# Per-slot semaphores, no range check on subject numbers, and TensorE's waits for copies by sample

**Trace summary.** One profiled execution on the slowest core, in us unless ns is written; L12 is line 12 of the kernel. 1 busy time (PEld: TensorE's weight loads), 2 busy tenths in 40 slices (PEclk: granted clock), 3 DMA queues, 4 the chain that ended last, 5 costly groups with the idle time before them and its releaser, 6 DMA issues.

```text
span 322.7 us, 3936 instructions
## 1 busy us (share of the span) xinstructions
PE 246.9 (77%) x1088; PEld 119.6 (37%) x1088; DVE 160.5 (50%) x131; ACT 133.8 (41%) x132; POOL 55.1 (17%) x140
## 2 busy tenths in 40 slices
PE   3289999999988786678786888666799686986500
PEld 3244444444444443334333434333344242542200
DVE  0417677677675265653355464446517366363600
ACT  1016466566664243444244443435506244242400
POOL 5032122122121011111111111111102011000000
PEclk9969999999999799999798899999959799798955
DMA  7999999999999999999999999999999999999995
GB/s 285 430 419 420 401 426 430 423 429 430 423 430 429 424 432 427 424 432 427 426 431 428 426 430 428 425 430 429 424 431 429 426 429 429 426 430 428 427 430 216
DMA packets 17559, 134.80 MB, mean 418 GB/s; under 512 B 1041, under 2 KB 1042, under 8 KB 1170
## 3 DMA queue, kind: packets, MB, share of 16 engines
q1 hardware_dynamic: 8848, 67.64, 50.1%
q10 hardware_dynamic: 8706, 67.11, 49.1%
HBM read 67.63 MB, written 67.11 MB: 418 GB/s over the span
## 4 chain that ended last, share of the span: by engine, by line
DMA 42%; PE 41%; issue 5%; DVE 4%; POOL 1%; ACT 1%; DVEq 1%; POOLq 0%; ACTq 0%; SPq 0%
PE products L165 39%; DMA out<-ring 28%; DMA ring<-x 13%; DVE ring L193 3%; PE products L144 2%; ACT ring L208 1%; POOL pick L105 1%; DVEq L44 1%; DVE table L180 1%; POOLq L124 0%; POOL selected L129 0%; ACTq L216 0%; POOL ones L98 0%; DVE pick L176 0%; DVEq L187 0%
## 5 line engine op out<-in xcount | busy, mean ns | idle before, releaser
L165 PE MATMUL products<-ring,selected 64*128 64x512 f32 x1024 | 241.3, 626 | 51.0 <-DVE ring L193 35.3
L193 DVE COPY ring<-products 64x1024 f32<-64x1024 f32 x128 | 156.4, 1222 | 134.6 <-PE products L165 132.7
L208 ACT COPY ring<-products 64x1024 f32<-64x1024 f32 x128 | 128.7, 1005 | 165.0 <-PE products L165 163.4
L165 PEld LDWEIGHTS products<-ring,selected 64*128 64x128 f32 x1024 | 114.9, 198 | 177.0 <-issue 127.7
L129 POOL COPY selected<-table 64x256 f32 x128 | 50.7, 396 | 228.3 <-PE products L165 185.5
L144 PE MATMUL products<-loaded,pick 32*128 32x256 f32 x64 | 5.5, 515 | 4.9 <-DVE pick L176 4.9
L208 ACT ACT_TABLE_LOAD x4 | 5.1, 1283 | 6.0 <-DVE ring L193 2.9
L144 PEld LDWEIGHTS products<-loaded,pick 32*128 32x128 f32 x64 | 4.8, 268 | 5.2 <-POOL pick L105 4.8
L180 DVE TENSOR_TENSOR table<-products,unit 128x1024 f32<-128x1024 f32 x2 | 3.7, 1927 | 5.8 <-PE products L144 5.8
L105 POOL TENSOR_SCALAR_AFFINE_SELECT pick<-ones 32x512 f32<-32x512 f32 x4 | 2.6, 658 | 0.3
L176 DVE COPY pick<-pick 128x512 f32<-128x512 f32 x1 | 0.4, 427 | 4.3 <-POOL pick L105 4.3
## 6 DMA issues: line engine op xcount, KB each, us to landing
ring<-x SPq DMA_DIRECT2D x32, 2048.0 KB, 21.9
out<-ring ACTq DMA_DIRECT2D x32, 2048.0 KB, 43.8
loaded<-weights SPq DMA_DIRECT2D x1, 512.0 KB, 3.6
subject_row<-subjects ACTq DMA_DIRECT2D x1, 0.5 KB
```

The lines of the kernel that those rows point to most:

```text
L165: last = nc.tensor.matmul(products[:, b, g, n * BANK:(n + 1) * BANK], selected[part, k, e * mixed:(e + 1) * mixed], ring[part, s, e * time ...
L193: nc.vector.tensor_copy(ring[0:HALF, s, b * times:(b + 1) * times], products[b * HALF:(b + 1) * HALF, s % PSUM_BUFS, 0, :]).then_inc(even_ ...
L208: nc.scalar.copy(ring[HALF:channels, s, b * times:(b + 1) * times], products[b * HALF:(b + 1) * HALF, s % PSUM_BUFS, 1, :]).then_inc(odd_d ...
```

**Old kernel.**

| what | before |
|---|---|
| median of 3 runs | 324.7 us (324.68 to 325.45) |
| the profiled execution's own time | 324.61 us |
| its span | 322.7 us |
| TensorE matmul busy | 246.9 us (77%) |
| VectorE busy | 160.5 us (50%) |
| ScalarE busy | 133.8 us (41%) |
| GpSimd busy | 55.1 us (17%) |
| read and written in HBM | 67.63 and 67.11 MB, 418 GB/s over the span |
| a load of x, 2 MB, issue to landing | 21.9 us |
| a store, 2 MB, issue to landing | 43.8 us |

**Computes.**

```python
# x (128, 128, 1024) f32, subjects (128,) int, weights (8, 128, 128) f32
w = weights[subjects]
out = x + jnp.einsum('bct,bcd->bdt', x, w)
```

**Patch.** The semaphores `weights_selected`, `product_ready`, `even_drained` and `odd_drained` become lists with one semaphore for each of the 16 slots of a turn. A wait's threshold then depends on the turn alone, where it was computed from the tile number. What a slot's first use needs is given by increments of the last slots at the start. The subject number is read without a range check in the kernel. TensorE, which waited for both samples' copies before a tile's first matmul, now waits for the even sample's copies before its first matmul on the even sample, and for the odd sample's before the first on the odd one.

```diff
--- before.py
+++ after.py
@@ -18,9 +18,6 @@
 QUARTER = 32
 
 SIDE = 8
-
-DRAINED_FREE = 2 * PSUM_BUFS
-PRODUCT_FREE = SELECT_BUFS
 
 
 def subject_mix_kernel(nc: bass.Bass, x: bass.AP, subjects: bass.AP, weights: bass.AP, out: bass.AP):
@@ -70,12 +67,18 @@
         unit_ready = sem("unit_ready")
         weights_spread = sem("weights_spread")
         table_ready = sem("table_ready")
-        weights_selected = sem("weights_selected")
+        weights_selected = [sem(f"weights_selected{s}") for s in range(TILES_PER_TURN)]
         x_loaded = [sem(f"x_loaded{s}") for s in range(0, TILES_PER_TURN, SPAN)]
         stored = [sem(f"stored{s}") for s in range(0, TILES_PER_TURN, SPAN)]
-        product_ready = sem("product_ready")
-        even_drained = sem("even_drained")
-        odd_drained = sem("odd_drained")
+
+        product_ready = [sem(f"product_ready{s}") for s in range(TILES_PER_TURN)]
+        even_drained = [sem(f"even_drained{s}") for s in range(TILES_PER_TURN)]
+        odd_drained = [sem(f"odd_drained{s}") for s in range(TILES_PER_TURN)]
+
+        def ahead(s, buffers):
+
+
+            return int(s >= TILES_PER_TURN - buffers)
 
         block = ctx.enter_context(nc.Block())
 
@@ -121,17 +124,19 @@
                     tile = turn * TILES_PER_TURN + s
                     for g in range(2):
                         part = slice(g * HALF, (g + 1) * HALF)
-                        subject = pool.value_load(subject_row[0:1, bass.ds(2 * tile + g, 1)],
-                                                  min_val=0, max_val=n_subjects - 1)
+
+                        subject = pool.value_load(subject_row[0:1, bass.ds(2 * tile + g, 1)]).with_bounds(
+                            min_val=0, max_val=n_subjects - 1)
                         if g == 0:
 
-                            pool.wait_ge(product_ready, PRODUCT_FREE + tile - SELECT_BUFS + 1)
+                            pool.wait_ge(product_ready[(s - SELECT_BUFS) % TILES_PER_TURN], turn + 1)
                         nc.gpsimd.tensor_copy(selected[part, k:k + 1, :],
-                                              table[part, bass.ds(subject, 1), :]).then_inc(weights_selected, 1)
+                                              table[part, bass.ds(subject, 1), :]).then_inc(weights_selected[s], 1)
 
         @block.tensor
         def _(pe):
-            pe.sem_inc(product_ready, PRODUCT_FREE)
+            for s in range(TILES_PER_TURN - SELECT_BUFS, TILES_PER_TURN):
+                pe.sem_inc(product_ready[s], 1)
             pe.wait_ge(pick_ready, quarters)
             pe.wait_ge(pick_doubled, 1)
             pe.wait_ge(weights_loaded, DMA)
@@ -150,28 +155,29 @@
 
             with pe.Fori(0, turns) as turn:
                 for s in range(TILES_PER_TURN):
-                    tile = turn * TILES_PER_TURN + s
                     k, b = s % SELECT_BUFS, s % PSUM_BUFS
+                    last_user = (s - PSUM_BUFS) % TILES_PER_TURN
                     if s % SPAN == 0:
                         pe.wait_ge(x_loaded[s // SPAN], turn * DMA + DMA)
-                    pe.wait_ge(weights_selected, 2 * tile + 2)
-
-                    pe.wait_ge(even_drained, DRAINED_FREE + 2 * (tile - PSUM_BUFS) + 2)
-                    pe.wait_ge(odd_drained, DRAINED_FREE + 2 * (tile - PSUM_BUFS) + 2)
+                    pe.wait_ge(weights_selected[s], 2 * turn + 2)
                     for n in range(banks):
                         for e in range(2):
                             for g in range(2):
                                 part = slice(g * HALF, (g + 1) * HALF)
+                                if n == 0 and e == 0:
+
+                                    pe.wait_ge((even_drained, odd_drained)[g][last_user], 2 * turn + 2)
                                 last = nc.tensor.matmul(
                                     products[:, b, g, n * BANK:(n + 1) * BANK],
                                     selected[part, k, e * mixed:(e + 1) * mixed],
                                     ring[part, s, e * times + n * BANK:e * times + (n + 1) * BANK],
                                     start=(e == 0), stop=(e == 1))
-                    last.then_inc(product_ready, 1)
+                    last.then_inc(product_ready[s], 1)
 
         @block.vector
         def _(dve):
-            dve.sem_inc(even_drained, DRAINED_FREE)
+            for s in range(TILES_PER_TURN - PSUM_BUFS, TILES_PER_TURN):
+                dve.sem_inc(even_drained[s], 2)
             dve.wait_ge(pick_ready, quarters)
             nc.vector.tensor_copy(pick[:, :, :, 1, :], pick[:, :, :, 0, :]).then_inc(pick_doubled, 1)
             dve.wait_ge(unit_ready, 2)
@@ -186,32 +192,32 @@
 
             with dve.Fori(0, turns) as turn:
                 for s in range(TILES_PER_TURN):
-                    tile = turn * TILES_PER_TURN + s
-
-                    dve.wait_ge(product_ready, PRODUCT_FREE + tile + 1)
+
+                    dve.wait_ge(product_ready[s], turn + 1 + ahead(s, SELECT_BUFS))
                     for b in range(2):
                         nc.vector.tensor_copy(ring[0:HALF, s, b * times:(b + 1) * times],
                                               products[b * HALF:(b + 1) * HALF, s % PSUM_BUFS, 0, :]
-                                              ).then_inc(even_drained, 1)
+                                              ).then_inc(even_drained[s], 1)
 
         @block.scalar
         def _(act):
             act.dma_start(subject_row[:], subjects.rearrange("(a b) -> a b", a=1)).then_inc(subjects_loaded, DMA)
-            act.sem_inc(odd_drained, DRAINED_FREE)
+            for s in range(TILES_PER_TURN - PSUM_BUFS, TILES_PER_TURN):
+                act.sem_inc(odd_drained[s], 2)
 
             with act.Fori(0, turns) as turn:
                 for s in range(TILES_PER_TURN):
                     tile = turn * TILES_PER_TURN + s
 
-                    act.wait_ge(product_ready, PRODUCT_FREE + tile + 1)
+                    act.wait_ge(product_ready[s], turn + 1 + ahead(s, SELECT_BUFS))
                     for b in range(2):
                         nc.scalar.copy(ring[HALF:channels, s, b * times:(b + 1) * times],
                                        products[b * HALF:(b + 1) * HALF, s % PSUM_BUFS, 1, :]
-                                       ).then_inc(odd_drained, 1)
+                                       ).then_inc(odd_drained[s], 1)
                     if s % SPAN == SPAN - 1:
 
-                        act.wait_ge(odd_drained, DRAINED_FREE + 2 * tile + 2)
-                        act.wait_ge(even_drained, DRAINED_FREE + 2 * tile + 2)
+                        act.wait_ge(odd_drained[s], 2 * turn + 2 + 2 * ahead(s, PSUM_BUFS))
+                        act.wait_ge(even_drained[s], 2 * turn + 2 + 2 * ahead(s, PSUM_BUFS))
                         at = s - SPAN + 1
                         act.dma_start(out_rows[:, bass.ds(tile - SPAN + 1, SPAN), :],
                                       ring[:, at:s + 1]).then_inc(stored[s // SPAN], DMA)
```

**After the run.** New time over old: 0.9966, so close to no change.

The changed kernel takes 323.83 us (median of 8 runs, 323.66 to 324.45); the kernel before takes 324.69 us beside it (8 runs, 324.32 to 325.45). The ratio is 0.9966 with a 95% interval of 0.9955 to 0.9978, that is 0.7 to 1.5 us less. The change is slightly faster, and clear of the noise. The runs of each kernel fall into two groups some 0.7 us apart, and the profiled execution of the changed kernel, 324.45 us with a span of 322.8 us, is in its upper group (two of eight), that of the kernel before, 324.61 us, in its lower one. The median span of the eight is 322.15 us. The two pages, 322.7 and 322.8 us, therefore do not show the gain. It has to be read from all runs, which list time and span each.

A forecast was written before the change was run, and what follows sets the result against it. The prediction took the DMA engines to bound the kernel, with the same bytes after the change. Earlier stores and loads would only wait in the full queue, so the terms summed to 0 us from 324.7 us: 324.7 us, range 323.8 to 325.6.

The forecast's parts named there:

- the DMA engines bound the kernel: From 40 to 80 us: DMA engines busy at 1.01, moving 427 GB/s; they bind, not the waits.
- stores issued a few microseconds earlier only wait longer in the queue: After the last store's issue at 305.46 us: queue full until about 318 us, so earlier stores give nothing.
- a shorter way on GpSimd to the weights gives nothing: GpSimd without the range check: it waits 185.5 us for TensorE in total, so a shorter path gives nothing.
- priced the split waits at nothing: TensorE's waits: splitting may return a few of 35.3 us, but the full DMA queue leaves 0 us on the path.
- The step that failed: At the kernel's start and end: first loads, start and drain after 318 us stay untouched by the change.
- the sum of 0 us: On the whole path: all effects of the change together come to 0 us, from 324.7 us.
- 35.3 us of TensorE's waits as waits for VectorE's copies: On TensorE: 35.3 us spent waiting for VectorE's copies, of which the split waits may give back a few.
- The prediction's faster case: In the DMA traffic: a smoother mix of reads and writes, perhaps 1 us; faster by over 0.3% had chance 0.09.

The follow-up runs named there:

- the first run with loops: Kernel before plus two small hardware loops of satisfied waits, 200 turns each, one on SyncE and one on GpSimd; 432.89 us.

**Why the prediction was wrong.**

**The main cause.** The gain of about 0.9 us by the medians came with the register and check instructions that the change removed (571 fewer instructions run), and none of it came from TensorE's moved waits. It has two parts.

About 0.27 us lies outside the span. The kernel before still fetches one 8 KB packet of instructions after its span has ended, and the changed kernel does not; time less span was 1.94 us over 35 runs of the kernel before and 1.67 us over 8 of the changed one. In all eleven kernels that were timed, the eight that had the packet showed 1.91 to 2.09 us, and the three without it 1.67 to 1.71 us. When the changed kernel's programs for ScalarE and VectorE were padded to their old length, the packet and the time outside came back (2.09 us) and the span did not move.

The other 0.65 us lie inside the span (322.80 to 322.15 us). The runs put them on the range check (0.35 us, taken out alone) and the semaphores by slot (0.3 us, alone), not on the split waits (0.0 us). By what way these two shorten the span is open.

The Trainium skill says in "Runtime: NRT & Kernel Launch", section "Instruction fetch mechanics", that a sequencer fetches its next block of instructions by its own DMA queue while it runs the current one, in blocks of 16 KiB, and that the cost of crossing a block is mostly hidden. This case agrees that it goes over the DMA engines. The block on SyncE was smaller: 512 waits added to its program in a straight line brought four more packets of 8 KB, some 8 us apart, one for each 128 instructions. And the cost was not hidden at the end: the packet after the span went with 0.27 us more outside it, and the straight line on SyncE made the last store land 4.1 us later.

**What the prediction had right.** It said that the DMA engines bound the kernel, and that stores issued a few microseconds earlier only wait longer in the queue. Measured: with 427 GB/s in the saturated stretch in both kernels, the last store was issued 1.56 us earlier in the profiled run and the bulk of the transfers still ended near 318.4 us. It said that a shorter way on GpSimd to the weights gives nothing, since GpSimd waits for TensorE; that wait only grew, from 185.5 to 197.7 us. And it priced the split waits at nothing: alone they gave 324.69 against 324.72 us.

**The step that failed** is "the first loads, the start and the drain after 318 us are untouched", and so the sum of 0 us; the kernel gained 0.9 us. The step took the 16 DMA engines as one and asked only when they are full together. The end is set by the last of them, which works alone after the others: from 320 us the DMA share was 0.06, one in sixteen. What falls on that one engine counts in full, though it hardly shows in the mean rate. That small things do reach it was shown by 512 idle instructions added to SyncE's program after its last load. They were over at 307.0 us, the last store was issued at 305.14 us (305.46 us before), the bulk of the transfers ended as before, and yet the last store landed 4.1 us later. That the 0.65 us of the change itself came off this engine is argued from there and not shown, since the profiled execution of the changed kernel has a span of 322.8 us. The prediction also had no term for time outside the span, though the page and the time beside it (322.7 and 324.61 us) showed 1.9 us there, and 0.27 us of the gain lay in it.

**A smaller miss.** The prediction read 35.3 us of TensorE's waits as waits for VectorE's copies, of which a few might come back. They did not shrink when the waits were split (34.6 us), and with semaphores by slot they were put down to the loads instead (46.6 us in the changed kernel), while the idle time stayed at 51.0 and 52.5 us. They were waits for loads all along: from 116 us on TensorE started 0.34 us after a load had landed in the kernel before, whatever the wait was named after, and 0.04 us after it in the changed one, every 9.8 us in both, the time of one load and one store at 427 GB/s.

The prediction's faster case, a smoother mix of reads and writes worth 1 us, had about the right size by luck; the rate did not move: from 40 to 300 us 111.16 MB were moved before and 111.15 MB after, 111.18 MB with the range check alone out and 111.14 MB with the semaphores by slot alone, and 0.02 MB are 0.05 us.

**What stays open** is how the check and the slots shorten the span. One packet fewer of the instruction queue (two instead of three between 16 and 322 us) came with the check's removal, and 8 KB at a sixteenth of 428 GB/s are 0.31 us, close to the 0.35 us measured. But the slots gave 0.3 us with all three packets still there, so packets alone do not explain the span. The number of instructions run fits more of the runs: 256 fewer gave 0.35 us, 287 fewer gave 0.3 us, 315 fewer (the whole change with the check put back) gave 0.2 us, 571 fewer gave 0.65 us, 513 more on GpSimd delayed the last landing by 0.8 us, and about 1,500 more in loops on SyncE delayed it by 2.1 us after the late loads and one packet are taken off, all 0.6 to 1.6 ns each. The first four are differences of medians, of which the small ones are near the noise, and the last two are read from one profile each. The number does not fit 513 more in a straight line on SyncE, with 4.1 us, or 8 ns each. There new instructions were brought in, and that cost more than the loop did: from 280 to 300 us the rate was 425 GB/s with the straight line, 427 with the loop and 428 in the kernel before. The four packets' own time, 1.2 us, does not cover it. Another run with loops, on SyncE and GpSimd, says nothing on this, because its first loop lasted until 110 us and the DMA engines ran dry. Every timed run here also has its span recorded, so whether these 0.6 to 1.6 ns for each instruction run come from its recording can't be told from these runs.

**What to carry to other kernels.**

Where the DMA engines are full from start to end, look at the last microseconds of the DMA share: if one engine in sixteen finishes alone, a few packets or a few hundred instructions can move the end, though no engine waits for them; here 512 added waits that were over 15 us before the old end moved it by 4.1 us. A change of 0.3% can then come with the length and the number of instructions, as here, and not from the waits that it was about. Compare time less span over many runs as well as the span, and take the parts one by one. Before trusting the name of a wait on several semaphores, see whether the starts after it keep the pace of a transfer, and at what distance they follow its landing.

**What the runs showed of the hardware.**

- One DMA engine ended some 3 us behind the bulk (near 318.4 and 321.8 us) in the kernel before and in the changed one; with 512 more instructions on SyncE it ended over 7 us behind (325.9 us).
- An 8 KB instruction packet after the end of the span went with 0.2 to 0.4 us more outside it, in all eleven kernels.
- 512 instructions in a straight line on SyncE brought four 8 KB packets of the instruction queue, one for each 128 instructions. At nearly the same number of waits run from 280 to 300 us, the straight line left 425 GB/s and a loop 427.
- With thresholds that depend on the turn alone, TensorE started 0.04 us after a load had landed, where it had been 0.34 us.
- A satisfied wait shows as 17 to 28 ns on SyncE, yet 512 of them in a line took 32.4 us there (274.6 to 307.0 us), 63 ns each, and 45.4 us on GpSimd (280.7 to 326.1 us), 89 ns each. A loop of four such instructions took 0.5 us a turn on SyncE (200 turns in 99 us), which spoiled the first run with loops.
